# Attention scores: the narrowest products of both passes, 128 columns wide in place of 256

## What was changed

In the first pass the product's width becomes P * (i + 1), so that for i = 0 it is 128 columns. In the second pass q0 becomes P * j, so that for j = 3 the product is 128 columns, written to the first 128 columns of each head's half bank; the mask product and the exponentials move to that place. All other widths are as before, and the number of instructions too.

```diff
             def mask2(u):
-                j = u // 2
-                at = P * j - min(P * j, T - 2 * P)
+                at = 0
                 if u >= PAIRED:
                     mm(in_pairs(banks2(u)[0])[:, :, at:at + P], ident_bf[:], later_bf[:].unsqueeze(1).to_broadcast([P, 2, P]),
...
-                width = max(2 * P, P * (i + 1))
+                width = P * (i + 1)
                 for hh, bank in enumerate(scores1(u, width)):
...
-                q0 = min(P * j, T - 2 * P)
+                q0 = P * j
                 if u >= PAIRED:
                     for hh in range(2):
-                        last = mm(in_pairs(banks2(u)[0])[:, hh, :], kst[0:ROWS, g, 2 * pr + hh, bass.ts(j, P)], qst[0:ROWS, g, 2 * pr + hh, q0:T],
+                        last = mm(in_pairs(banks2(u)[0])[:, hh, 0:T - q0], kst[0:ROWS, g, 2 * pr + hh, bass.ts(j, P)], qst[0:ROWS, g, 2 * pr + hh, q0:T],
                                   start=False, stop=True, skip_group_check=True)
...
             def exps(t, u):
                 j, pr = u // 2, u % 2
-                q0 = min(P * j, T - 2 * P)
+                q0 = P * j
```

## What the kernel has to compute

```python
def _L0_attn_ref(x, Wq, bq, Wk, bk, Wv, bv, Wo, bo):
    ...
    q = _apply_rope(q, cos, sin)
    k = _apply_rope(k, cos, sin)
    scores = jnp.einsum('bhqd,bhkd->bhqk', q, k) / jnp.sqrt(jnp.float32(dh))
    causal = jnp.tril(jnp.ones((t, t), dtype=bool))
    scores = jnp.where(causal[None, None, :, :], scores, -jnp.inf)
    attn = jax.nn.softmax(scores, axis=-1)
    out = jnp.einsum('bhqk,bhkd->bhqd', attn, v)
    out = out.transpose(0, 2, 1, 3).reshape(b, t, c)
    return out @ Wo.T + bo
x = x + _L0_attn_ref(_layernorm(x, axis=-1), ...)
x = x + _L0_ffn_ref(_layernorm(x, axis=-1), ...)
```

## The kernel as it stood

| | |
|---|---|
| median of 3 runs | 1225.86 us (1225.7 to 1227.26) |
| profiled execution | 1225.67 us, span 1223.9 us |
| TensorE matmul busy | 1180.7 us, 96% of the span |
| TensorE weight load busy | 1006.6 us, 82% |
| VectorE busy | 729.4 us, 60% |
| ScalarE busy | 480.6 us, 39% |
| GpSimd busy | 675.2 us, 55% |

### Profiler output for the unedited kernel

One profiled execution on the slowest core, in us unless ns is written; L12 is line 12 of the kernel. 1 busy time (PEld: TensorE's weight loads), 2 busy tenths in 40 slices (PEclk: granted clock), 3 DMA queues, 4 the chain that ended last, 5 costly groups with the idle time before them and its releaser, 6 DMA issues. The chain is left out here.

```text
span 1223.9 us, 22765 instructions
## 1 busy us (share of the span) xinstructions
PE 1180.7 (96%) x8356; PEld 1006.6 (82%) x8356; DVE 729.4 (60%) x1560; ACT 480.6 (39%) x988; POOL 675.2 (55%) x948
## 2 busy tenths in 40 slices
PE   5899999999999999988999999999999999999998
PEld 4466767676766676578999999999999999999987
DVE  7878788888888877764433333343333333334876
ACT  2155455545454555542322323333333223232330
POOL 3335342636353540787666555676676665557773
PEclk9999999999999999999999999999999999999999
DMA  5876745555555555343122122131211221224645
GB/s 130 258 246 198 227 122 158 153 145 149 148 146 152 142 147 165 101 141 110 61 70 65 65 71 87 51 105 62 70 61 61 70 66 65 71 78 135 207 125 167
DMA packets 83678, 148.36 MB, mean 121 GB/s; under 512 B 9951, under 2 KB 61044, under 8 KB 79598
## 3 DMA queue, kind: packets, MB, share of 16 engines
q1 hardware_dynamic: 65664, 111.38, 31.5%
q0 software_dynamic: 7936, 26.34, 6.4%
q10 hardware_dynamic: 9968, 9.19, 2.4%
HBM read 93.57 MB, written 53.61 MB: 120 GB/s over the span
## 5 line engine op out<-in xcount | busy, mean ns | idle before, releaser
L1794 POOL TENSOR_TENSOR al<-hid,ah 128x384 fp32r<-128x384 f32 (+1 forms) x168 | 179.9, 1071 | 206.3 <-DVE ah L1641 206.3
L1605 ACT ACTIVATE fc<-ps,b_fc 128x384 f32<-128x384 f32 (+1 forms) x192 | 115.6, 602 | 441.7 <-PE ps L80 437.8
L1748 DVE SCALAR_TENSOR_TENSOR gated<-ps,b_gate,fc 128x384 f32<-128x384 f32 (+1 forms) x192 | 123.2, 642 | 209.9 <-PE ps L80 208.5
L913 DVE TENSOR_REDUCE mx<-ps 128x2 f32<-128x256 f32 (+3 forms) x256 | 205.7, 818 | 27.6 <-PE ps L490 25.5
L490 PE MATMUL ps<-kst,qst 65*128 65x256 f32 (+2 forms) x512 | 145.9, 366 | 4.6 <-DMA kst<-qk_parts 4.6
L672 ACT ACTIVATE probs<-ps 128x512 f32<-128x512 f32 (+1 forms) x256 | 122.3, 545 | 49.4 <-PE ps L508 48.0
L1735 DVE TENSOR_TENSOR o_sb<-ps,b_proj 128x256 f32<-128x256 f32 x80 | 33.9, 424 | 155.7 <-PE ps L80 145.1
L664 ACT ACTIVATE probs<-ps 128x256 f32<-128x256 f32 (+1 forms) x128 | 62.7, 491 | 126.5 <-PE ps L502 125.5
L1568 ACT ACTIVATE hid<-gated 128x384 f32<-128x384 f32 (+1 forms) x192 | 102.7, 535 | 15.3 <-POOL al L1794 9.5
L80 PE MATMUL ps<-xh,wg_hi 128*128 128x384 f32 (+1 forms) x384 | 103.1, 350 | 0.4 <-DVE gated L1748 0.4
L80 PE MATMUL ps<-xl,wg_hi 128*128 128x384 f32 (+1 forms) x384 | 102.8, 349 | 0.0
(11 more groups left out here) (214 smaller groups left out, 2488.3 us busy)
## 6 DMA issues: line engine op xcount, KB each, us to landing
qst<-qk_parts SPq DMA_DIRECT2D x62, 256.0 KB, 4.9
kst<-qk_parts SPq DMA_DIRECT2D x62, 256.0 KB, 5.4
qk_parts<-hilo SPq DMA_DIRECT2D x30, 512.0 KB, 4.3
slot_tokens<-zeros POOLq DMA_DIRECT2D x12, 816.0 KB, 5.8
rows<-slot_tokens SPq DMA_DIRECT2D x24, 384.0 KB, 4.0
slot_outputs<-o_sb SPq DMA_DIRECT2D x72, 128.0 KB, 1.7
raw<-in_wf SPq DMA_DIRECT2D x8, 1024.0 KB, 5.5
raw<-in_wg SPq DMA_DIRECT2D x8, 1024.0 KB, 7.4
```

The lines of the kernel that those rows point to most:

```text
L913: V.reduce_max(mx[:, g % 2, 2 * pr:2 * pr + 2, i], both[:, :, 0:P * (i + 1)], AXX)\
L1605: A(fc[:, hc % 2, 0:width], ps[:, FC + hc % 2, 0:width], ACT.Identity, bias=b_fc[:, e, hc:hc + 1]).then_inc(fc_out, 1)
L1748: V.scalar_tensor_tensor(gated[:, hc % 2, 0:width], ps[:, GATE + hc % 2, 0:width], b_gate[:, e, hc:hc + 1], fc[:, hc % 2, 0:width], ALU.ad ...
L1794: G.tensor_tensor(al[:, at, 0:width], hid[:, hc % 2, 0:width], ah[:, at, 0:width].bitcast(F32), ALU.subtract).then_inc(al_done, 1)
```

## Expected

TensorE was taken to bound the attention stretch, busy 44.45 us in 45. The 256 narrow products, at 95 ns more each, add 24.3 us to 1225.9, giving about 1250 us, with a range of 1220 to 1260.

## Measured

The edit hardly moved the run time (-0.28%).

The changed kernel takes 1224.31 us (median of 14 runs, 1221.99 to 1225.84), the kernel before 1226.21 us (14 runs). The ratio is 0.9972, with a 95% interval of 0.9959 to 0.9986: 3.4 us faster, 1.7 to 5.0. The two medians are 1.9 us apart, inside that interval too. The forecast was 1250 us.

What follows compares the result with a forecast made beforehand.

Steps and rivals of the forecast that it cites:

- the rivals: Narrow products keep the wide rate, 1218 us (faster: 0.17); stationary loads hold both passes, 1226 us (within 0.2%: 0.13).
- the pace of the narrow product: Attention, both passes: 256 narrow float32r products fall to plain float32 pace, 95 ns more each, 24.3 us; slower: 0.70.
- the transposes: Second-pass slots: a 128-column float32 transpose takes about 123 ns, so a 128-wide product with fresh 4-byte tile needn't be faster.
- The faster side: First-pass products, loads hidden behind the mask product, save 53 ns each, second pass a little more: 1218 us; faster: 0.17.
- One for one to the end: Attention stretch: lengthening or shortening TensorE's stream moves the end nearly one for one; TensorE busy 44.45 us of 45.

## Afterwards

### Why the prediction was wrong

**The outcome.** The change makes the kernel 3.4 us faster (interval 1.7 to 5.0); 24 us slower was forecast, at 1250 us. The time lies inside the stated range of 1220 to 1260 us, but that is no merit of the mechanism: the range was wide enough to hold the rivals, and faster had been given a chance of 0.17.

**The main cause of the measured outcome.** A 128-column float32r product streams at the full rate, but its stationary tile, 128 columns of 4 bytes, takes about 0.11 us to load, twice as long as its stream. So the loads keep most of what the columns would give. The first pass is the one for the row maxima, the second the transposed one for the exponentials; each has 8 changed slots a sequence. The columns taken away are 1.71 us a sequence at 2.4 GHz (32 products of 128 columns); the slots that hold them (a slot is TensorE's work on two heads of one block, from one mask product to the next; 8 slots make a group of four heads, 4 groups a sequence) got 0.41 us shorter, a quarter of it (fifteen of the sixteen; the last differs between kernels of one width). The test: with the stationary tiles of these products halved and all widths as in the change, the changed slots got 0.86 us shorter; with halved tiles and 256 columns they changed by 0.01 us at most. And with 64 columns in place of 128 the first-pass slots gained nothing more: the second product of their pair holds TensorE for 0.112 us with 128 columns as with 64, and for 0.061 us once its tile is halved.

**The step that failed: the pace of the narrow product.** The prediction said that no float32r product here was narrower than 256 columns, and took it as likelier than not that narrow ones fall to the pace of the plain float32 product with wo, 215 ns in place of 120, so 95 ns more for each of 256 products, 24.3 us. In the changed kernel the two 128-column products of a second-pass pair start 0.06 us apart (304.65 and 304.71), half of the 0.12 us before. In a first-pass pair, where the loads follow each other without a gap, it is 0.14 us in place of 0.20, and the product behind the pair starts after another 0.11 in place of 0.12. The term is not mis-sized but has the wrong sign. The product with wo was no evidence: it is another type and counts as two records, while the narrow float32r product stays one record, as the wide ones are. A pace that nothing in the trace showed was given 70%.

**The step that was right and not followed: the transposes.** The prediction read that a float32 transpose of 128 columns takes about 123 ns, as much as a float32r product of 256, and that a narrow product with a fresh 4-byte tile need not be faster. That was the load, and it was left out of the forecast. It appears one product later than looked for: the narrow second-pass pair takes 0.17 us in place of 0.24, and the unchanged transposes behind it 0.48 in place of 0.44, as their first tile has less stream to hide behind. In a slot where a bf16 mask product follows, whose loads start 0.06 us apart, or the product with the values, whose tile has 17 columns, the slot keeps 0.06 us; where the pair is followed by a float32r product with a 128-column tile (slot 6 of group 1) it keeps nothing (0.00 us). The Trainium skill, page "TensorE: Matmul & The Clock Gate", section "LDWEIGHTS (loading the stationary operand)", puts the ns of a load at its columns divided by 1.2. By that an estimate is 107 ns for 128 columns and 53 for 64. The trace agrees: loads start 0.11 to 0.12 us apart, and 64 columns fewer took 54 ns less (137 against 191 ns). The same page of the Trainium skill, section "Weight-path perf modes — Fast Weight Load (FWL) and DoubleRow", has the fast load on for 128 weights of a type that is not FP32. The trace agrees: loads of 128-column bf16 tiles start 0.06 us apart, those of 4-byte tiles 0.11.

**The faster side was mis-sized too.** As the strongest rival the prediction had the first-pass products save 53 ns each, as their load would hide behind the mask product, and 1218 us in all. It was the other way round: a first-pass slot gave 0.016 us (0.13 us for eight), a second-pass slot 0.04 (0.28 us for seven). In a first-pass slot four 4-byte tiles come in a row, two for each pass, and their loads follow each other without a gap before and after alike, 0.34 to 0.35 us from the start of the first to that of the last. The narrow pair saves 0.06 us and the wide pair behind it gives 0.04 back.

**One for one to the end: partly.** The prediction held that what shortens TensorE's stream in attention moves the end nearly one for one. Of the 0.41 us a sequence, 0.16 was lost again in one wait. VectorE, from the value projection of one sequence on, works without a pause until TensorE needs the maxima of slot 2 in group 0 of the next. Before, VectorE's first row and the mask product that waits for it:

```profile
201.46 0.69 DVE L892 TENSOR_TENSOR v_sb<-ps,bv_all 128x512 f32<-128x512 f32 x1 [1.06 <-PE ps L80]
...
208.22 0.29 PE L479 MATMUL ps<-later_bf,ident_bf 128*128 128x128 bf16 x2
```

and after:

```profile
200.38 0.69 DVE L891 TENSOR_TENSOR v_sb<-ps,bv_all 128x512 f32<-128x512 f32 x1 [1.06 <-PE ps L80]
...
207.14 0.28 PE L478 MATMUL ps<-later_bf,ident_bf 128*128 128x128 bf16 x2 [0.25 <-DVE mx L912]
```

6.76 us in both. Four of the 16 changed slots of a sequence lie in that stretch, and what they gained is what the wait grew by, in every kernel run: 0.15 and 0.16 us in the change, 0.13 and 0.13 with the second pass alone, 0.18 and 0.19 with 64 columns, 0.19 and 0.20 with halved tiles, 0.00 and 0.00 with halved tiles at 256 columns. An average of 44.4 busy us in 45 for TensorE hid that another engine set the pace for a ninth of each 60 us.

**The sum.** 0.24 us a sequence are 1.9 us for eight, against 3.4 us measured (1.7 to 5.0), 1.9 us between the two medians and 2.4 us between the two profiled spans. At 73 us from the start the changed kernel was 0.83 us ahead, but at that place a kernel with all widths as before was 0.42 us ahead, so the start varies by half of that with no change of width, and how much of its lead is the change stays open.

### What to carry to other kernels

Count the loads as well as the columns: a product is worth narrowing down to where its stream is as long as the load of the next stationary tile, here about 256 columns for 4-byte tiles, and what lies below that shows up as a longer neighbour. A pace that the trace doesn't show is a question, not a term: here the start distance of two narrow products settles the sign. When TensorE has been made shorter, look for stretches in which another engine works without a pause; here what was gained inside such a stretch was lost again in full.

### What the runs showed of the hardware that was not expected

A float32r product of 128 columns keeps the rate of the wide ones: 0.06 us from its start to the next, where its load was ready. One of 64 columns, in the kernel with the widths halved again, does too: 0.033 us (median of 40 second-pass pairs).

A shift of 0.1 us between two engines lengthened one instruction by 1.1 us, in each of five sequences. A VectorE subtraction of 128x4 elements took 1.25 us in place of 0.16 when a GpSimd multiplication of 128x512 (1.29 us) had begun 0.05 us before it. With the subtraction out of the way, a float32 to bf16 cast in SBUF, which began 0.02 us after the multiplication, took 1.32 us in place of 0.20. Two reductions from PSUM in the same place ran through, at 0.69 us each as elsewhere. The Trainium skill, page "SBUF — State Buffer", section "SBUF: two separate sides", has VectorE and GpSimd take a shared pair of ports under an exclusive lock, VectorE where it reads two SBUF inputs while GpSimd reads SBUF, or runs in a 2-port mode, and the later one is blocked for the whole instruction of the other. The traces agree for the subtraction, which has two SBUF inputs and ended 0.02 us after the multiplication; the cast has one and ended 0.05 us after it, and no trace shows the mode it ran in. In the kernel before, the subtraction starts 0.07 to 0.08 us ahead of the multiplication in the five sequences, in the changed one 0.04 us; with the halved tiles, where TensorE had gained more, it starts 0.05 to 0.07 us behind, and the gain was gone.
